# GpSimd's outer products behind the last token shift, and the pads of the next turn cleared inside the linear attention

## The chip, the cores and the metric

The kernel runs on one core of a Trainium2 chip. The metric is the device time of one launch in microseconds (us). Three runs of the kernel before the change took 1313.04 to 1314.56 us, with a median of 1314.02 us.

## The reference

The input x is [8, 256, 128] (eight sequences of 256 tokens with 128 channels), the context has the same shape. Four blocks follow each other, each added to the stream through a tanh gate:

```python
x = x + tanh(g_xattn[0]) * softmax_attention(layernorm(x), ctx)      # 16 heads of 8
x = x + tanh(g_ffn[0])   * local_transformer(layernorm(x))           # 2 layers
x = x + tanh(g_xattn[1]) * causal_linear_attention(layernorm(x), ctx)
x = x + tanh(g_ffn[1])   * experts(layernorm(x))                     # 32 experts, top 8, and a shared one
```

A layer of the local transformer computes attention over windows of 64 tokens and then a gated feed-forward. Both read "shifted" tokens: channels 64 to 127 come from the token before.

```python
def shift_token(t):                      # t is [batch, tokens, 128]
    t1, t2 = split(t, 2, axis=-1)
    return concatenate([t1, t2 shifted down by one token], axis=-1)
x = x + attention(shift_token(x)) @ wo
h = layernorm(shift_token(x)) * lg + lb
a, g = split(h @ w1 + b1, 2);  x = x + (a * gelu(g)) @ w2 + b2
```

The causal linear attention keeps, for each of 16 heads, a running sum over the tokens of the outer product of key feature and value (8 x 8), and divides the query's product with it by a running sum of the key features:

```python
Si = Si + outer(k, v);  Zi = Zi + k
out = (q @ Si) / (q * Zi + 1e-6)
```

## The kernel before

The sequences are handled in pairs, in four turns (`TURNS`). A turn has four token tiles of 128 (`T`), 512 tokens in all. Each of the engines has its own instruction list, written out by hand; the lists meet only at semaphores, and each engine works its own list strictly in order. A turn runs through `front` and `attention` (softmax attention), `local` (two layers) and `linear` (linear attention). The experts of turn i are worked on during the attention of turn i + 1, and at the end of the kernel for the last turn. Most temporary tensors share one SBUF tensor, `arena`, at column offsets, so a tensor can be written only once the last reader of what lay there before is done.

These places matter for the change:

- **The end of layer 1 of `local`.** TensorE's `output(1)` (L972) gives the attention's result of the second sequence. VectorE's `output_added(1)` adds it to the stream (L1777) and calls `shifted(1)`: two fp32 copies from SBUF to SBUF (L1617, L1618), the second of which raises `s_shifted`. TensorE then centres the shifted tokens (L631), ScalarE squares them (L1197), TensorE takes the variance (L635), ScalarE loads a function table (L1192) and takes logarithm and exponential (L1204, L1206), VectorE multiplies (L1522) and applies the affine step (L1772). Beside it TensorE runs `contracted(0)` (L1019), six matmuls of the second feed-forward product for the first sequence. Then come `hidden(1, c)` (L1012, twelve matmuls on the normalised tokens), `running(0)` (L854), and `contracted(1)` (L1019), whose result VectorE adds in `layer_added` (L1674, L1681). The same two lines handle the first sequence, between L1772 and the `times_gelu` instructions (L1791).
- **GpSimd's outer products (L587).** Four instructions, one to a token tile, each 128 x 1024 fp32, read the key features and values and write `outer`, which lies where the attention's `o_tok` and `oT` lay. They wait for the fourth `s_l_output`, i.e. for `output(1)` of layer 1. `running(0)` waits for the first of them.
- **GpSimd in `linear`.** Three additions (L595, L597, L599) for one token tile's numerator, then the bias `bog` onto the stream (L602), then, once the last normalised tokens of the turn are there (`s_normal`), the bias `bdg` (L604).
- **The pads.** At the head of a turn GpSimd clears the unused columns of the bf16 key stack (L557), clears the 2048 columns of the values `va` (L559), waits for that, and writes ones into two columns (L562). ScalarE's copy into `va` (L1228) and TensorE's transposes of the stack (L679) wait for `s_padded`. GpSimd's list has no break between turns: the pads of turn i + 1 follow the `bdg` addition of turn i.
- **The routing.** After the logits, ScalarE's exponential (L1422) releases VectorE's `+ 1` on 128 x 128 values (L1880), and from there VectorE works through the reciprocal (L1882), top 8 (L1885, L1888), the weights (to L1898) and then the splitting of the next turn's keys into three bf16 parts (L1526 to L1548), for which TensorE's transposes (L679) wait.

The SBUF ranges concerned are `stack` at columns 0 to 2047 of `arena`, `va` at 5376 to 7423, `outer` at 8192 to 12287, and `prod` (the products with the query) at 4096 to 6143.

Of the kernel before, what the change touches and what calls it, by code (L numbers as in the profile page):

```python
# [21 lines left out]
NB = 2  # L22
TURNS = B // NB
TPB = N // 128
T = NB * TPB
TOK = T * 128
H, DH = 16, 8
SLOT = 64
LH, LD, WIN = 8, 64, 64
LAYERS = 2  # L30
# [73 lines left out]
def flamingo(nc, a, out):  # L104

    with ExitStack() as ctx:
# [6 lines left out]
        def sem(name, per_turn=0):  # L113

            s = ctx.enter_context(nc.semaphore(name))
            PER_TURN[s.num] = per_turn
            return s
# [107 lines left out]
        def part(at, cols, tile=arena):  # L225
            return tile[:, at:at + cols]

        def square(m):

            return qk_sq[:, m % 2 + 2 * (m // (2 * T - 2)), :]  # L230
# [5 lines left out]
        stack = part(0, 2048).bitcast(BF16).rearrange("p (t h s) -> p t h s", t=T, h=H)  # L236
# [4 lines left out]
        va = part(5376, T * H * VW).rearrange("p (a e x) -> p a e x", e=2, x=VW)  # L241
# [83 lines left out]
        s_padded = sem("s_padded", 2)  # L325
# [20 lines left out]
        s_shifted = sem("s_shifted", 8)  # L346
# [26 lines left out]
        s_l_output = sem("s_l_output", 4)  # L373
# [24 lines left out]
        s_c_quotient = sem("s_c_quotient", 4)  # L398
# [26 lines left out]
        def flat(t):  # L425
            return t.rearrange("p t d -> p (t d)")
# [98 lines left out]
        @block.gpsimd  # L525
        def _(pool):
            for n, c in enumerate("qkv"):
                pool.dma_start(row[:, 128 * n:128 * n + 128],
                               a[f"L1_xattn_b{c}"].rearrange("(a n) -> a n", a=1).to_broadcast([3, 128])).then_inc(s_bias_rows, 16)
            pool.dma_start(row[:, 384:384 + E], a["L1_ffn_br"].rearrange("(a n) -> a n", a=1).to_broadcast([3, E]))\  # L530
                .then_inc(s_bias_rows, 16)

            pool.wait_ge(s_constants, 16)
            pool.wait_ge(s_bias_vectors, 16 * len(bias_loads))
            h2 = LD // 2
            for l in range(LAYERS):
                for t in range(TPB):
                    for k in range(2):
                        nc.gpsimd.tensor_tensor(rot[:, l, t, k, 0, :], rot_c[:, t, k, 0, :], qksc[:, l, k, :], ALU.mult)
                        nc.gpsimd.tensor_tensor(rot[:, l, t, k, 1, 0:h2], rot_c[:, t, k, 1, 0:h2],  # L540
                                                qksc[:, l, k, h2:LD], ALU.mult)
                        last = nc.gpsimd.tensor_tensor(rot[:, l, t, k, 1, h2:LD], rot_c[:, t, k, 1, h2:LD],
                                                       qksc[:, l, k, 0:h2], ALU.mult)
            last.then_inc(s_tables, 1)
            pool.wait_ge(s_tables, 1)
            pool.wait_ge(s_setup, SET)


            def pair_turn(i):

                xT = xTs[i % 2]

                def of(s, n):

                    return PER_TURN[s.num] * i + n

                nc.gpsimd.memset(stack[:, :, :, 51:SLOT], 0.0)  # L557

                nc.gpsimd.memset(va[:, :, :, :], 0.0).then_inc(s_padded, 1)  # L559
                pool.wait_ge(s_padded, of(s_padded, 1))  # L560
                for e in range(2):
                    last = nc.gpsimd.memset(va[:, :, e, 9 * e + DH:9 * e + DH + 1], 1.0)  # L562
                last.then_inc(s_padded, 1)

                pool.wait_ge(s_projection_out, of(s_projection_out, 2))
                nc.gpsimd.tensor_scalar(kf_min[:, :], flat(kf), 0.0, None, ALU.min).then_inc(s_c_k_min, 1)
                for l in range(LAYERS):
                    for m in range(2 * T):

                        pool.wait_ge(s_l_projection_out, of(s_l_projection_out, l * 3 * T + 3 * (m // 2) + m % 2 + 1))  # L570
                        tab = rot[:, l, (m // 2) % TPB, m % 2, 1, :].unsqueeze(1)
                        h2 = LD // 2
                        nc.gpsimd.tensor_tensor(qk_s[:, m, :, 0:h2], qk[:, m, :, h2:LD],  # L573
                                                tab[:, :, 0:h2].to_broadcast([128, LH, h2]), ALU.mult)
                        nc.gpsimd.tensor_tensor(qk_s[:, m, :, h2:LD], qk[:, m, :, 0:h2],  # L575
                                                tab[:, :, h2:LD].to_broadcast([128, LH, h2]), ALU.mult)\
                          .then_inc(s_l_sine, 1)
                        if m >= 2 * TPB:
                            if m < 2 * T - 2:
                                pool.wait_ge(s_l_sums, of(s_l_sums, l * 2 * T + m - 1))  # L580
                            raw = qk[:, m, :, :].rearrange("p h d -> p (h d)")
                            nc.gpsimd.tensor_tensor(square(m), raw, raw, ALU.mult).then_inc(s_l_squared_pool, 1)

                pool.wait_ge(s_l_output, of(s_l_output, NB * LAYERS))
                pool.wait_ge(s_c_k_feature, of(s_c_k_feature, 1))
                for t in range(T):
                    nc.gpsimd.tensor_tensor(  # L587
                        outer[:, t, :].rearrange("p (h a d) -> p h a d", h=H, a=DH),
                        kf[:, t, :].rearrange("p (h a) -> p h a", h=H).unsqueeze(3).to_broadcast([128, H, DH, DH]),
                        vc[:, t, :].rearrange("p (h d) -> p h d", h=H).unsqueeze(2).to_broadcast([128, H, DH, DH]),  # L590
                        ALU.mult).then_inc(s_c_outer, 1)

                pool.wait_ge(s_c_times_q, of(s_c_times_q, 4))
                p4 = prod[:, 1, :].rearrange("p (a d) -> p a d", d=DH)
                nc.gpsimd.tensor_tensor(p4[:, :, 0:4], p4[:, :, 0:4], p4[:, :, 4:8], ALU.add).then_inc(s_c_pool_sum, 1)  # L595
                pool.wait_ge(s_c_pool_sum, of(s_c_pool_sum, 1))
                nc.gpsimd.tensor_tensor(p4[:, :, 0:2], p4[:, :, 0:2], p4[:, :, 2:4], ALU.add).then_inc(s_c_pool_sum, 1)  # L597
                pool.wait_ge(s_c_pool_sum, of(s_c_pool_sum, 2))
                nc.gpsimd.tensor_tensor(nv[:, 1, :].unsqueeze(2), p4[:, :, 0:1], p4[:, :, 1:2], ALU.add).then_inc(s_c_pool_sum, 1)  # L599

                pool.wait_ge(s_normal, of(s_normal, 5 * NB))
                nc.gpsimd.tensor_scalar(xT[:, :], xT[:, :], bog[:, :], None, ALU.add).then_inc(s_bias_added, 1)  # L602
                pool.wait_ge(s_normal, of(s_normal, 6 * NB))
                nc.gpsimd.tensor_scalar(xT[:, :], xT[:, :], bdg[:, :], None, ALU.add).then_inc(s_bias_added, 1)  # L604

            for i in range(TURNS):
                pair_turn(i)
# [1368 lines left out]
```

## Time and profile before

| | |
|---|---|
| median of three runs | 1314.02 us |
| the profiled execution | 1314.08 us |
| its span, first to last instruction | 1312.3 us |
| mean granted TensorE clock | 0.894 of full |
| busy: TensorE, VectorE, ScalarE, GpSimd | 80%, 58%, 42%, 17% |

All times of rows come from the one profiled execution. A row of a timeline gives the start and the duration in us, engine, line of the kernel, operation, the tensors written and read, and in brackets how long the engine sat idle before and who ended that. The granted clock is a share of TensorE's full speed: 1.00 is 2.4 GHz and 0.50 is 1.2 GHz. The four turns start their work alike, about 321 us apart.

### The profile page before, as it was taken

What the parts mean: (1) busy time and instruction counts of PE and PEld (TensorE: products, weight loads), DVE (VectorE), ACT (ScalarE), POOL (GpSimd) and SP (SyncE); (2) the same over time, 40 slices, a digit from 0 to 9 for tenths busy, and PEclk for the clock granted to TensorE, in tenths of its full rate; (3) what the DMA queues carried; (4) which work ended last, traced back from release to release, by engine and by line L of the source; (5) the groups of instructions that cost most, each with busy time, mean ns of one, the idle gap of its engine ahead of it and who ended that gap; (6) DMA issues with size and microseconds to landing.
All of it is one profiled execution on the core that took longest, in us unless ns stands there. A gap on an engine that the chain in (4) does not pass through costs nothing.

```text
span 1312.3 us, 17245 instructions
## 1 busy us (share of the span) xinstructions
PE 1045.0 (80%) x6500; PEld 619.3 (47%) x6500; DVE 765.8 (58%) x1569; ACT 545.9 (42%) x1060; POOL 228.1 (17%) x248
## 2 busy tenths in 40 slices
PE   3877878866996888885799688777679878788788
PEld 3444646544342564653444356554434336556332
DVE  3646374365765737446585564745467564663566
ACT  3363454433443455433254436433325344634222
POOL 3013041220001305022000321312100041322100
PEclk9598989885997998987699799898779989998889
DMA  9020000001121000000012000000101200000021
GB/s 244 21 34 1 1 0 1 1 0 35 50 54 36 1 1 0 1 1 20 23 50 53 28 1 0 2 0 0 35 24 51 42 8 1 0 1 1 0 83 56
DMA packets 60866, 31.68 MB, mean 24 GB/s; under 512 B 38189, under 2 KB 51184, under 8 KB 60784
## 3 DMA queue, kind: packets, MB, share of 16 engines
q1 hardware_dynamic: 59684, 30.42, 8.6%
q8 instruction: 52, 0.85, 0.3%
q10 hardware_dynamic: 972, 0.16, 0.1%
q14 instruction: 30, 0.25, 0.1%
q0 software_dynamic: 128, 0.01, 0.0%
HBM read 28.02 MB, written 2.36 MB: 23 GB/s over the span
## 4 chain that ended last, share of the span: by engine, by line
PE 62%; DVE 24%; ACT 8%; issue 4%; DMA 1%; ACTq 0%; POOL 0%; DVEq 0%; SPq 0%
PE bank L843 5%; PE bank L1113 4%; PE bank L941 4%; PE bank L1106 4%; PE bank L1117 3%; PE bank L1012 3%; PE bank L901 3%; PE bank L927 3%; PE bank L766 2%; PE bank L972 2%; PE bank L631 2%; PE bank L723 2%; PE bank L942 2%; PE bank L751 2%; DVE mx L1721 2%
## 5 line engine op out<-in xcount | busy, mean ns | idle before, releaser
L573 POOL TENSOR_TENSOR arena<-arena,rot 128x256 f32<-128x256 f32 x64 | 51.0, 797 | 611.7 <-ACT arena L1309 611.7
L843 PE MATMUL bank<-w_qkv,hT 128*128 128x512 f32 x192 | 104.0, 688 | 24.4 <-DVE hT L1618 21.8
L1912 DVE SCALAR_TENSOR_TENSOR arena<-bank,vcol,wb 128x512 f32<-128x512 f32 x64 | 48.1, 751 | 87.2 <-ACT arena L1434 59.8
L1261 ACT ACTIVATE PT<-bank 128x512 f32<-128x512 f32 x128 | 69.5, 595 | 64.6 <-PE bank L751 64.3
L1592 DVE TENSOR_REDUCE mx<-bank 128x2 f32<-128x512 f32 x128 | 81.9, 684 | 13.4 <-PE bank L723 13.3
L1434 ACT ACTIVATE arena<-bank,vhalf 128x512 f32<-128x512 f32 (+1 forms) x68 | 46.7, 687 | 101.7 <-PE bank L1106 101.6
L1113 PE MATMUL bank<-nT,w_u 128*128 128x512 f32 x128 | 75.4, 673 | 4.5 <-DVE arena L1926 4.5
L1721 DVE TENSOR_REDUCE mx<-bank 128x2 f32<-128x384 f32 (+1 forms) x96 | 53.3, 597 | 41.7 <-PE bank L901 41.7
L1309 ACT ACTIVATE arena<-bank 128x512 f32<-128x512 f32 x64 | 37.9, 593 | 94.1 <-PE bank L843 94.0
L843 PEld LDWEIGHTS bank<-w_qkv,hT 128*128 128x128 f32 x192 | 40.8, 222 | 74.8 <-issue 54.8
L1366 ACT ACTIVATE PT<-bank 128x320 f32<-128x320 f32 x128 | 48.8, 433 | 64.9 <-PE bank L927 64.9
L1106 PE MATMUL bank<-nT,w_g 128*128 128x512 f32 x128 | 71.9, 644 | 0.2 <-DVE arena L1912 0.2
L941 PE MATMUL bank<-PT,lv 128*65 128x192 f32 x256 | 65.4, 337 | 5.5 <-ACT PT L1366 5.5
L1734 DVE RECIPROCAL rsum<-bank 128x4 f32<-128x4 f32 x64 | 11.5, 180 | 99.7 <-PE bank L955 99.0
L1553 DVE TENSOR_TENSOR arena<-arena,qk_in 128x512 f32<-128x512 f32 x64 | 49.8, 819 | 28.4 <-ACT qk_in L1296 28.4
L1117 PE MATMUL bank<-arena,w_d 128*128 128x512 f32 x120 | 63.9, 615 | 0.0
L1012 PE MATMUL bank<-nT,w 128*128 128x256 f32 (+1 forms) x192 | 50.4, 400 | 9.1 <-DVE nT L1772 9.1
L723 PE MATMUL bank<-arena,lq 64*128 64x256 bf16 x256 | 41.1, 308 | 20.2 <-DVE mx L1592 19.0
L587 POOL TENSOR_TENSOR arena<-kv_c 128x1024 f32<-128x1024 f32 x16 | 31.1, 1972 | 147.9 <-PE bank L972 147.9
L881 PE MATMUL bank<-cf,arena 128*128 128x128 f32 x256 | 38.6, 288 | 21.4 <-DVE arena L1553 21.4
L1926 DVE SCALAR_TENSOR_TENSOR arena<-bank,vcol,arena 128x512 f32<-128x512 f32 (+1 forms) x68 | 51.0, 751 | 7.1 <-PE bank L1113 4.8
L575 POOL TENSOR_TENSOR arena<-arena,rot 128x256 f32<-128x256 f32 x64 | 55.1, 860 | 0.0
(229 smaller groups left out, 2226.1 us busy)
## 6 DMA issues: line engine op xcount, KB each, us to landing
wb<-w_dram SPq DMA_DIRECT2D x128, 128.0 KB, 2.9
w_qkv<-in_L_ffn_wqkv SPq DMA_DIRECT2D x2, 768.0 KB
x_tok<-in_x SPq DMA_DIRECT2D x4, 256.0 KB, 3.1
c_tok<-in_ctx SPq DMA_DIRECT2D x4, 256.0 KB, 3.8
order_dram<-att SPq DMA_DIRECT2D x16, 64.0 KB, 4.1
x_tok<-order_dram SPq DMA_DIRECT2D x8, 128.0 KB, 2.1
out<-o_out SPq DMA_DIRECT2D x4, 256.0 KB, 2.3
w<-in_L_ffn_w SPq DMA_DIRECT2D x2, 341.0 KB
```

The source lines that it names most:

```text
L573: nc.gpsimd.tensor_tensor(qk_s[:, m, :, 0:h2], qk[:, m, :, h2:LD], tab[:, :, 0:h2].to_broadcast([128, LH, h2]), ALU.mult)
L575: nc.gpsimd.tensor_tensor(qk_s[:, m, :, h2:LD], qk[:, m, :, 0:h2], tab[:, :, h2:LD].to_broadcast([128, LH, h2]), ALU.mult)\
L723: last = mm(bank[3 + e][:, 256 * ps:256 * ps + 256], qS[r, p, 128 * t:128 * t + 128], kS[r, p, N * (t // TPB):N * (t // TPB) + N], start=p ...
L843: mm(bank[proj[n % 6]][:, :], hT[:, :, :].rearrange("p b n -> p (b n)")[:, 128 * t:128 * t + 128], w_qkv[:, l, INNER * part:INNER * part + ...
L941: mm(o[:, 0:192], lv[:, TPB * bb, h, :], P[:, 0:192], start=True, stop=True)
L1012: last = mm(bank[ffb[b][c]][0:w, N * half:N * half + N], w_1[:, l, at:at + w], nT[:, cols(b)], start=True, stop=True)
L1106: mm(bank[2][0:m, :], w, nT[:, :], start=True, stop=True).then_inc(s_e_gate, 1)
L1113: mm(bank[1][0:m, :], w, nT[:, :], start=True, stop=True).then_inc(s_e_up, 1)
L1117: mm(bank[0][:, :], w_d[:, n - 2, :], hm[:, (n - 1) % 2, :], start=False, stop=False).then_inc(s_e_down, 1)
L1261: A(PT[:, n % 4, :, :].rearrange("p a b -> p (a b)"), bank[5 + n % 2][:, :], ACT.Exp, scale=float(DH) ** -0.5).then_inc(s_a_exp, 1)
L1592: V.tensor_reduce(mx[:, t, 8 * e + 2 * pp:8 * e + 2 * pp + 2], bank[3 + e][:, :].rearrange("p (a k) -> p a k", a=2), AX_X, ALU.max).then_i ...
L1721: V.tensor_reduce(mx[:, TPB * bb + t, h0:min(h0 + 2 * per, H):2], bank[mring[n % 4]][:, 0:w * per].rearrange("p (h k) -> p h k", h=per), A ...
```

## The change

Two things are moved on GpSimd. The outer products wait for the eighth `s_shifted` of the turn (the second copy of the last token shift) instead of the fourth `s_l_output`. The pads of turn i + 1 are no longer written after turn i's last addition: the key stack's are cleared right behind the outer products of turn i, and the values' behind the `bog` addition, with a new wait for all four quotients of the linear attention (`s_c_quotient`). Only turn 0 still clears its pads at its head. The numbers of instructions and their shapes stay as they are.

```diff
--- before.py
+++ after.py
@@ -546,22 +546,29 @@
             pool.wait_ge(s_setup, SET)
 
 
-            def pair_turn(i):
-
-                xT = xTs[i % 2]
-
-                def of(s, n):
-
-                    return PER_TURN[s.num] * i + n
+            def stack_padded():
 
                 nc.gpsimd.memset(stack[:, :, :, 51:SLOT], 0.0)
 
+            def values_padded(i):
+
                 nc.gpsimd.memset(va[:, :, :, :], 0.0).then_inc(s_padded, 1)
-                pool.wait_ge(s_padded, of(s_padded, 1))
+                pool.wait_ge(s_padded, 2 * i + 1)
                 for e in range(2):
                     last = nc.gpsimd.memset(va[:, :, e, 9 * e + DH:9 * e + DH + 1], 1.0)
                 last.then_inc(s_padded, 1)
 
+            def pair_turn(i):
+
+                xT = xTs[i % 2]
+
+                def of(s, n):
+
+                    return PER_TURN[s.num] * i + n
+
+                if i == 0:
+                    stack_padded()
+                    values_padded(0)
                 pool.wait_ge(s_projection_out, of(s_projection_out, 2))
                 nc.gpsimd.tensor_scalar(kf_min[:, :], flat(kf), 0.0, None, ALU.min).then_inc(s_c_k_min, 1)
                 for l in range(LAYERS):
@@ -581,7 +588,7 @@
                             raw = qk[:, m, :, :].rearrange("p h d -> p (h d)")
                             nc.gpsimd.tensor_tensor(square(m), raw, raw, ALU.mult).then_inc(s_l_squared_pool, 1)
 
-                pool.wait_ge(s_l_output, of(s_l_output, NB * LAYERS))
+                pool.wait_ge(s_shifted, of(s_shifted, 2 * NB * LAYERS))
                 pool.wait_ge(s_c_k_feature, of(s_c_k_feature, 1))
                 for t in range(T):
                     nc.gpsimd.tensor_tensor(
@@ -589,6 +596,8 @@
                         kf[:, t, :].rearrange("p (h a) -> p h a", h=H).unsqueeze(3).to_broadcast([128, H, DH, DH]),
                         vc[:, t, :].rearrange("p (h d) -> p h d", h=H).unsqueeze(2).to_broadcast([128, H, DH, DH]),
                         ALU.mult).then_inc(s_c_outer, 1)
+                if i + 1 < TURNS:
+                    stack_padded()
 
                 pool.wait_ge(s_c_times_q, of(s_c_times_q, 4))
                 p4 = prod[:, 1, :].rearrange("p (a d) -> p a d", d=DH)
@@ -600,6 +609,9 @@
 
                 pool.wait_ge(s_normal, of(s_normal, 5 * NB))
                 nc.gpsimd.tensor_scalar(xT[:, :], xT[:, :], bog[:, :], None, ALU.add).then_inc(s_bias_added, 1)
+                if i + 1 < TURNS:
+                    pool.wait_ge(s_c_quotient, of(s_c_quotient, T))
+                    values_padded(i + 1)
                 pool.wait_ge(s_normal, of(s_normal, 6 * NB))
                 nc.gpsimd.tensor_scalar(xT[:, :], xT[:, :], bdg[:, :], None, ALU.add).then_inc(s_bias_added, 1)
```

## Rows read from the trace of the kernel before

**Rows 1.** The page: the chain that ended last, shares of the span by engine.

```profile
PE 62%; DVE 24%; ACT 8%; issue 4%; DMA 1%; ACTq 0%; POOL 0%; DVEq 0%; SPq 0%
```

**Rows 2.** The chain of waits in turn 0: start, length, what.

```profile
240.60 1.96 DVE hT L1618
...
248.08 3.27 PE bank L1012 x12
...
289.87 1.71 DVE arena L1880
```

**Rows 3.** Durations by line on VectorE: shortest/median/longest in ns, first and last start.

```profile
L1617 DVE COPY hT<-fT x32: 284/285/1686, 86.9 to 1201.8; 64x256 f32<-64x256 f32 x32
...
L1618 DVE COPY hT<-fT x32: 291/291/1949, 87.2 to 1203.5; 64x255 f32<-64x255 f32 x32
...
L1880 DVE TENSOR_SCALAR arena<-arena x4: 227/1702/1702, 289.9 to 1249.4; 128x128 f32<-128x128 f32 x4
...
L1772 DVE TENSOR_SCALAR nT<-nT,vcol x16: 411/414/414, 155.8 to 1209.8; 128x256 f32<-128x256 f32 x16
```

**Rows 4.** VectorE's timeline, end of layer 1 of turn 0.

```profile
238.45 0.42 DVE L1777 TENSOR_TENSOR fT<-fT,bank 128x256 f32<-128x256 f32 x1 [2.62 <-PE bank L972]
238.90 1.69 DVE L1617 COPY hT<-fT 64x256 f32<-64x256 f32 x1
240.60 1.95 DVE L1618 COPY hT<-fT 64x255 f32<-64x255 f32 x1
242.58 0.87 DVE L1791 SCALAR_TENSOR_TENSOR arena<-bank,vcol,arena 128x256 f32<-128x256 f32 x2
...
246.88 0.41 DVE L1772 TENSOR_SCALAR nT<-nT,vcol 128x256 f32<-128x256 f32 x1
...
254.40 0.48 DVE L1674 SCALAR_TENSOR_TENSOR fT<-bank,vcol,fT 128x256 f32<-128x256 f32 x1 [2.03 <-PE bank L1019]
```

**Rows 5.** GpSimd's timeline, turn 0: outer products, first addition, clearing of the values.

```profile
238.49 7.78 POOL L587 TENSOR_TENSOR arena<-kv_c 128x1024 f32<-128x1024 f32 x4 [36.92 <-PE bank L972]
...
268.61 1.27 POOL L595 TENSOR_TENSOR arena<-arena 128x512 f32<-128x512 f32 x1 [22.34 <-DVE arena L1826]
...
289.68 1.80 POOL L559 MEMSET arena<- 128x2048 f32 x1
```

**Rows 6.** The last turn, where no pads follow.

```profile
1249.35 0.23 DVE L1880 TENSOR_SCALAR arena<-arena 128x128 f32<-128x128 f32 x1 [1.03 <-ACT arena L1422]
```

**Rows 7.** VectorE's timeline: an instruction that reads two SBUF tensors.

```profile
268.69 1.74 DVE L1861 SCALAR_TENSOR_TENSOR ln_sq<-ln_sq,ln_r 128x512 f32<-128x512 f32 x1 [0.16 <-ACT ln_r L1409]
```

**Rows 8.** TensorE's timeline, turn 0.

```profile
233.67 1.13 PE L1012 MATMUL bank<-nT,w 128*128 128x256 f32 x4 [0.61 <-DVE nT L1772]
...
242.60 1.22 PE L631 MATMUL bank<-hT,cf 128*128 128x256 f32 x2 [3.33 <-DVE hT L1618]
...
245.31 2.77 PE L1019 MATMUL bank<-arena,w 128*128 128x256 f32 x6
...
252.90 1.46 PE L1019 MATMUL bank<-arena,w 128*128 128x256 f32 x6
```

**Rows 9.** Stretches: busy time by engine, granted clock, DMA share, GB/s.

```profile
242.50:249.00 6.50, 5.92 (x13) 4.31 (x14) 2.61 (x7) 3.75 (x5) 3.77 (x2) 0.50 0.00 0
107.00:111.00 4.00, 2.08 (x16) 1.36 (x13) 3.09 (x3) 2.92 (x7) 3.64 (x4) 1.00 0.00 0
299.10:320.50 21.40, 16.58 (x93) 11.41 (x93) 10.02 (x31) 8.35 (x9) 0.10 (x1) 0.50 0.17 50
```

**Rows 10.** ScalarE's timeline: the square of the centred tokens.

```profile
243.86 0.38 ACT L1197 ACTIVATE ln_sq<-bank 128x256 f32<-128x256 f32 x1 [4.08 <-PE bank L631]
```

**Rows 11.** Turn 1 on VectorE: first and last row of the same stretch.

```profile
559.61 0.42 DVE L1777 TENSOR_TENSOR fT<-fT,bank 128x256 f32<-128x256 f32 x1 [2.62 <-PE bank L972]
...
575.41 0.48 DVE L1674 SCALAR_TENSOR_TENSOR fT<-bank,vcol,fT 128x256 f32<-128x256 f32 x1 [2.03 <-PE bank L1019]
```

**Rows 12.** VectorE's timeline: the wait behind the last quotient, turn 0.

```profile
281.06 0.48 DVE L1855 SCALAR_TENSOR_TENSOR xT<-bank,tg,xT 128x256 f32<-128x256 f32 x1 [2.26 <-PE bank L1074]
```

More of the change, by code:

```diff
@@ L546, in _ @@
             pool.wait_ge(s_setup, SET)
+            def stack_padded():
+                nc.gpsimd.memset(stack[:, :, :, 51:SLOT], 0.0)
+            def values_padded(i):
+                nc.gpsimd.memset(va[:, :, :, :], 0.0).then_inc(s_padded, 1)
+                pool.wait_ge(s_padded, 2 * i + 1)
+                for e in range(2):
+                    last = nc.gpsimd.memset(va[:, :, e, 9 * e + DH:9 * e + DH + 1], 1.0)
+                last.then_inc(s_padded, 1)
             def pair_turn(i):
@@ L555, in of @@
                     return PER_TURN[s.num] * i + n
-                nc.gpsimd.memset(stack[:, :, :, 51:SLOT], 0.0)
-                nc.gpsimd.memset(va[:, :, :, :], 0.0).then_inc(s_padded, 1)
-                pool.wait_ge(s_padded, of(s_padded, 1))
-                for e in range(2):
-                    last = nc.gpsimd.memset(va[:, :, e, 9 * e + DH:9 * e + DH + 1], 1.0)
-                last.then_inc(s_padded, 1)
+                if i == 0:
+                    stack_padded()
+                    values_padded(0)
                 pool.wait_ge(s_projection_out, of(s_projection_out, 2))
```

## Prediction

> **What bounds the kernel now.** I read the chain that ended last first. TensorE holds 62% of it, VectorE 24%, ScalarE 8%, GpSimd 0% [rows 1]. So no GpSimd instruction can be shortened for profit; the change can pay only through what GpSimd does to others. The chain in order of time, at the two places where GpSimd's list is edited, shows VectorE: 1.96 us of it are the second copy of the last token shift, 1.71 us the addition of one to 128 x 128 values ahead of the routing [rows 2]. Third, I looked whether these are natural lengths. By line, the shift copies take 0.285 and 0.291 us in the median of 32, at most 1.686 and 1.949; L1880 takes 1.702 in three of its four executions and 0.227 in one [rows 3]. The reader should lay VectorE's and GpSimd's timelines side by side: the first copy starts at 238.90, 0.41 us after the outer products did, and lasts until 240.59; an outer product is 7.78 / 4 = 1.95 us, so the first ends at 240.44. The second copy lasts until 242.55, the second outer product ends at 242.38 [rows 4, 5]. Each copy waited for the outer product that was running, and then did its 0.15 us or so of work. L1880 starts at 289.87 under the memset of 289.68 to 291.48 and ends at 291.57 [rows 2, 5]; in the last turn no pads follow, and it takes 0.23 [rows 6]. Who is held up this way differs: two L1791 (one PSUM input, one SBUF input) took 0.87 together under the third outer product, 0.43 each against 0.48 alone for the like-formed L1674 [rows 4]; L1861 with two SBUF tensors took 1.74 under L595 and ended 0.55 after it [rows 5, 7].
>
> The last view is TensorE's. It idles 3.33 us for the shift [rows 8], and for the following 6.5 us it has the clock of 0.50, i.e. 1.2 GHz instead of 2.4 [rows 9]. Six L1019 matmuls take 2.77 there and 1.46 later at full clock [rows 8].
>
> **Part 1: the outer products wait for the shift.** The copies return to 0.285 and 0.291: (1.69 - 0.285) + (1.95 - 0.291) = 3.06 us, all of it on the chain. In turn 0 the shift then ends at 239.50 instead of 242.55. TensorE's idle time falls to about 0.3 us, and I expect the clock to stay at 1.00. From there:
>
> - The centring takes some 0.7 (half of 1.22 [rows 8], and a little since it starts an idle pipe) instead of 1.22: another 0.53.
> - From ScalarE's square at 243.86 to the end of the affine step at 247.29 are 3.43 us [rows 4, 10]. That stretch is ScalarE's and VectorE's (a table load lies in it, which hides TensorE's variance), so it stays. The affine step ends at 247.29 - 3.06 - 0.53 = 243.70.
> - Before, hidden(1, c) waited not for that but for TensorE's own slow contracted(0), until 248.08 [rows 2]. At full clock contracted(0) is over by 242.8, so hidden(1, c) starts at 243.71: 4.37 earlier. TensorE idles about 1 us ahead of it.
> - The twelve L1012 took 3.27 from 248.08 on, mostly at half clock. At full clock four take 1.13 with their start [rows 8], and eight more at under 1.46 / 6 = 0.24 each (the 1.46 holds the pipe's start once), some 1.7: 2.85 together. They end at 246.56 instead of 251.35, which is 4.79.
>
> What follows (running(0), contracted(1)) had the full clock before too and moves along. From L1777 to the last L1674 turn 0 took 254.40 - 238.45 = 15.95, so 11.16 remain; turn 1 took 575.41 - 559.61 = 15.80 and turns 2 and 3 the same within 0.02 [rows 4, 11]. The gains are 4.8 + 3 x 4.64 = 18.7 us.
>
> What is late next: the outer products start at 239.5 instead of 238.5 and end at 241.5, 243.4, 245.4 and 247.3. running(0) wants the first at 246.6, five us after it is done; the later ones are wanted later still, so the delay of 1.0 costs nothing. Under them lie now other VectorE instructions. L1674 and L1522 have one SBUF input like L1791: no cost. The first sequence's L1681 reads two SBUF tensors: it would start at 244.2 and wait until 245.4, ending at 245.7; the L1791 behind it wants to start at 245.4, and the third of these only at 247.05, so the 0.3 are gone before contracted(1) comes at 248.3. Cost 0; if that cover were gone, at most one outer product, 1.95 a turn. L1772 reads one SBUF tensor; its 0.413 for 256 columns [rows 3] against 0.285 for a copy of 256 and 0.227 for L1880's 128 say that it takes its columns singly, where those two take them in pairs; I take it as not held.
>
> The Trainium skill, "SBUF — State Buffer", section "Who interferes with whom", says that GpSimd and VectorE share one port pair exclusively and counts tensor_scalar among the operations that can claim it, as copies do. By that rule L1772 may be held as well, and the sum would be about 1299, a rival below; the duration above is what speaks for the other reading, and no row has L1772 beside GpSimd.
>
> **Part 2: the stack's pads behind the outer products.** 0.79 us of GpSimd at 247.3. VectorE then runs L1791 or is idle, and GpSimd's next work comes 20 us later. Cost 0; if a copy stood there, 0.8 a turn.
>
> **Part 3: the values' pads behind the bog addition.** In the old clock of turn 0 the last quotient is done at 278.8, 2.26 us before VectorE's next instruction at 281.06 [rows 12], so the memset of 1.80 and the ones, some 2.1 in all, fill that gap. And that instruction reads PSUM and one SBUF tensor: cost 0; if it were held, less than 0.2. If the quotient wait lasted longer, only the bdg addition is queued behind it, and its reader is the turn's very last addition, 60 us later. What goes is the memset under L1880: 1.702 - 0.227 = 1.475, three times, 4.4 us. VectorE is the only worker from there to the stack transposes of the next turn, so all of it counts; TensorE's idle time ahead of the transposes stays as long as it is, since the weights' transposes move too. Pads finished early release ScalarE's copy 0.7 sooner, off the chain: 0.
>
> **Sum.** 1314.08 (the profiled execution; the median is 1314.02) - 18.7 - 4.4 = 1291.0 us.
>
> **Rivals.**
>
> A. The clock falls all the same. TensorE idles three times in 4.4 us (0.3, 0.4, 1.0) and works 2.7. For it: the chip granted 0.50 after 3.33 us of idleness, and nothing shows how little would do. Against: from 107 to 111 TensorE was busy only 2.08 of 4 us and kept 1.00 [rows 9]. If the fall comes at the same work as before, a turn gains the 3.06 alone: 12.2 + 4.4, 1297.4. If it comes late, at hidden(1, c), 6.5 us at half clock cost 3.2 of the 4.7 and a turn gains 1.4: 1304. The Trainium skill, "TensorE: Matmul & The Clock Gate", section "What's actually happening", says that the activity is looked at in a rhythm of its own, independent of the kernel; by it the four turns could differ.
>
> B. L1772 is held by an outer product. It would start at 243.3, just ahead of the second one's end at 243.4: nearly free there, but if 0.2 later it waits until 245.4, and hidden(1, c) starts 2.0 later: 4 x 2.0 = 8, 1299.
>
> C. The clock also stays up at the next turn's front. From 299.1 to 320.5 it was at 0.50 throughout, with TensorE 16.6 us busy [rows 9]; some 7 us of that are its own stretch of the chain, so 3.5 a turn, three times: 1280.5. Against: the idle time in front of it keeps its length.
>
> D. The change doesn't do what it says: something else stretches the copies. Then only L1880's 4.4 come: 1309.7. Against: four turns with the same ends, and 28 short copies.
>
> E. Slower: GpSimd holds up every VectorE instruction that touches SBUF, one per outer product. Then the two L1791, L1522 and L1772 leave at 241.5, 243.4, 245.4 and 247.3, the affine step ends at 247.7 instead of 247.29, TensorE has idled 5 us and does the twelve L1012 at half clock in 5.2 instead of 3.27, and half of running(0) too: 3.3 a turn, 13.2 - 4.4, 1322.8. It decides from two held one-input instructions on. Against it stands the 0.87 of the L1791 pair.
>
> **How the numbers follow.** Forecast 60%, A 20%, B 8%, C 5%, D 3%, E 2%, and 2% for no change by causes that I don't see. The range of 1286 to 1303 holds the forecast with A and B but for A's last us; left out are C, D, E and the rest, some 15 in 100. The measurement can tell 0.2% (2.6 us) from no change. Faster by more: 0.95; within: 0.03; slower: 0.02.
>
> **What would show it.** L1617 and L1618 all at about 0.29, and the first outer product starting after the last of them; TensorE's idle time ahead of L631 under 0.5 us, and the clock at 1.00 from there to running(0): if it is 0.50, A. L1772 at 0.41: if longer, B. L1880 at 0.23 four times. L1681 of the first sequence near 1.5 us without delay behind it. From L1777 to the last L1674 11.2 us a turn. The prediction fails if the copies stay long, or if that stretch shrinks and the stretch behind it grows.

## The result

The changed kernel takes 1303.07 us in the median of six runs (1302.36 to 1304.45) against 1314.32 before: the ratio is 0.9916 with a 95% interval of 0.9904 to 0.9928. It is faster by 11 us, clear of noise and about half of the 23 forecast, and lies just outside the stated range (1303). The profiled execution took 1302.36 us, its span is 1300.6.

The shift copies and L1880 did what the prediction said, in all turns. Rows by line on VectorE in the changed kernel (L1629 and L1630 were L1617 and L1618, L1892 was L1880, L1784 was L1772; shortest/median/longest in ns); they answer to [rows 3]:

```profile
L1629 DVE COPY hT<-fT x32: 284/285/288, 86.2 to 1189.9; 64x256 f32<-64x256 f32 x32
L1630 DVE COPY hT<-fT x32: 291/291/293, 86.5 to 1190.2; 64x255 f32<-64x255 f32 x32
L1892 DVE TENSOR_SCALAR arena<-arena x4: 227/227/229, 290.9 to 1236.7; 128x128 f32<-128x128 f32 x4
L1784 DVE TENSOR_SCALAR nT<-nT,vcol x16: 412/414/2190, 156.7 to 1194.3; 128x256 f32<-128x256 f32 x16
```

The fourth line is the one that was not to be there: an affine step of 2.19 us. VectorE, GpSimd and TensorE at the end of layer 1 of turn 0 (L1686 and L1693 were L1674 and L1681, L1024 was L1012); the rows answer to [rows 4, 5, 8]:

```profile
240.57 0.29 DVE L1630 COPY hT<-fT 64x255 f32<-64x255 f32 x1
...
244.21 0.42 DVE L1534 TENSOR_TENSOR nT<-bank,ln_r 128x256 f32<-128x256 f32 x1 [2.45 <-ACT ln_r L1218]
244.67 2.19 DVE L1784 TENSOR_SCALAR nT<-nT,vcol 128x256 f32<-128x256 f32 x1
246.78 0.47 DVE L1686 SCALAR_TENSOR_TENSOR fT<-bank,vcol,fT 128x256 f32<-128x256 f32 x1
247.29 1.66 DVE L1693 SCALAR_TENSOR_TENSOR xT<-fT,tg,xT 128x256 f32<-128x256 f32 x1
...
240.94 7.73 POOL L594 TENSOR_TENSOR arena<-kv_c 128x1024 f32<-128x1024 f32 x4 [37.99 <-DVE hT L1630]
...
240.91 0.70 PE L643 MATMUL bank<-hT,cf 128*128 128x256 f32 x2 [0.27 <-DVE hT L1630]
242.62 1.46 PE L1031 MATMUL bank<-arena,w 128*128 128x256 f32 x6
246.91 4.54 PE L1024 MATMUL bank<-nT,w 128*128 128x256 f32 x12 [2.83 <-DVE nT L1784]
```

The reader should see three things. TensorE's idle time for the shift fell from 3.33 to 0.27 us, the centring took 0.70, contracted(0) 1.46: all at full clock and as worked out. The affine step started at 244.67, 0.13 us before the second outer product ended (240.94 + 2 x 1.93 = 244.80), and was held beyond that end: it waited for the end of the third as well, near 246.7. So TensorE idled 2.83 us a few steps later, and the twelve matmuls behind it took 4.54 where 2.85 were forecast. The clock says why, in two stretches of the changed kernel (the granted clock is the third number from the end):

```profile
244.00:246.80 2.80, 0.08 (x1) 0.00 (x0) 2.55 (x3) 1.46 (x2) 2.80 (x3) 1.00 0.00 0
246.90:251.20 4.30, 4.29 (x12) 3.19 (x13) 2.90 (x4) 0.95 (x2) 2.50 (x2) 0.61 0.00 0
```

Where the 11.72 us between the two profiled executions come from, by starts of instructions on VectorE (the stretch is from the last L1777, now L1789, of a turn to its last L1674, now L1686):

| piece | sum of its terms, us |
|---|---|
| up to the stretch of turn 0 | +1.36 |
| the stretch, 15.95, 15.80, 15.80, 15.78 became 14.70, 14.67, 14.70, 14.70 | -4.56 |
| from it to L1880, four times | +2.29 |
| L1880 to the end of the keys' splitting, three times | -4.45 |
| from there to the next turn's stretch: 260.85, 260.77, 260.80 became 256.46, 259.27, 259.36 | -7.33 |
| the end of the kernel | +0.97 |

Only the fourth line is as forecast. The second holds 4.6 of 18.7, and the fifth is in no term of the sum; where it lies is read under experiment 6. The first is not the edit's: that moment lies anywhere from 237.7 to 240.6 in the traces of this case, between kernels too that do not differ up to there.

### The profile page after: what moved, and what is told of

Read it like the earlier page. It is cut to its first block, busy times and chain, and to the rows that moved or that the text cites. A ratio compares the mean times of both kernels' runs of the same rounds, so it can differ in the third digit from the quotient of the medians.

```text
span 1300.6 us, 17245 instructions
## 1 busy us (share of the span) xinstructions
PE 1038.5 (80%) x6500; PEld 613.7 (47%) x6500; DVE 760.4 (58%) x1569; ACT 547.0 (42%) x1060; POOL 227.7 (18%) x248
## 4 chain that ended last, share of the span: by engine, by line
PE 62%; DVE 23%; ACT 9%; issue 4%; ACTq 0%; DMA 0%; POOL 0%; DVEq 0%
PE bank L855 5%; PE bank L1125 4%; PE bank L1118 4%; PE bank L953 4%; PE bank L1024 4%; PE bank L913 3%; PE bank L1129 3%; PE bank L939 3%; PE bank L778 2%; PE bank L643 2%; PE bank L984 2%; PE bank L735 2%; PE bank L954 2%; DVE mx L1733 2%; PE bank L763 2%
## 5 line engine op out<-in xcount | busy, mean ns | idle before, releaser
L1024 PE MATMUL bank<-nT,w 128*128 128x256 f32 (+1 forms) x192 | 55.1, 430 | 20.5 <-DVE nT L1784 20.5
```

Source lines behind the costliest of these rows:

```text
L1024: last = mm(bank[ffb[b][c]][0:w, N * half:N * half + N], w_1[:, l, at:at + w], nT[:, cols(b)], start=True, stop=True)
```

## Experiments

All times are medians; the kernel before was timed beside each (1313.8 to 1314.6). "Theory" and "rival" are meant as each expectation puts them. "The stretch" is the one of the table.

**1. Each part alone.** The outer products alone:

```diff
-                pool.wait_ge(s_l_output, of(s_l_output, NB * LAYERS))
+                pool.wait_ge(s_shifted, of(s_shifted, 2 * NB * LAYERS))
```

> The outer products wait for the shift as in the changed kernel; the pads stay at the head of the turn. If the two parts are independent, L1880 is back at 1.70 us in three turns and its stretch to the last stack memset at 8.9 instead of 7.4: the changed kernel's 1303.1 + 4.4 = 1307.5 us. The affine step of the second sequence should again be held for 2.19 us and the stretch from the last stream addition of the local attention to the last layer addition take 14.7. Rival: the pads' move cost something elsewhere (the stretch from the last layer addition to the routing is 0.3 to 0.9 longer in the changed kernel); then this one comes out at 1305 to 1306.

Measured: 1315.33 (1313.94 to 1320.46), ratio 1.0020 (1.0006 to 1.0033). In the profile the affine step is held for 2.19 again and the stretch is 14.69 or 14.70 in all turns, over one us shorter than before; and yet nothing is gained. Both theories fell: they had 1307.5 and 1305 to 1306. The ten executions of this one kernel lie in two groups: six at 1313.9 to 1315.4 with a mean granted clock of 0.897 to 0.900, four at 1319.4 to 1320.5 with 0.887 or 0.888. So the time of one and the same program moves by 5 us together with TensorE's clock.

The pads alone, as an edit of the changed kernel:

```diff
-                pool.wait_ge(s_shifted, of(s_shifted, 2 * NB * LAYERS))
+                pool.wait_ge(s_l_output, of(s_l_output, NB * LAYERS))
```

> Only the pads are moved; the outer products start with the attention's output as before. From the rows of before: 3 x 1.475 = 4.4 us less, 1309.9. Rival (the move also pays or costs between the turns, where the changed kernel gained 1.5 us a turn that no term of my sum holds): 1305.5 if all of that comes from the pads.

Measured: 1306.01 (1302.77 to 1308.70), ratio 0.9931 (0.9913 to 0.9948). That is 8.5 us and not 4.4; the rival's number fits. So the small part of the forecast did three quarters of the work, and the large part none by itself. One moved pad did hold something here: in turn 1 the affine step started 0.15 us after the stack's memset (L551), whose end came 0.63 later, and took 0.78. In turns 0 and 2 it started 0.12 before that end, with nothing queued behind the memset, and took its usual 0.41.

**2. The hold taken away, in two ways.** The outer products wait for the affine step instead:

```diff
-                pool.wait_ge(s_shifted, of(s_shifted, 2 * NB * LAYERS))
+                pool.wait_ge(s_l_affine, of(s_l_affine, NB * LAYERS))
```

> The changed kernel, but the outer products wait for the last affine step of the turn (s_l_affine) instead of the shift. Theory: in the changed kernel the affine step ran into an outer product and was held (2.19 us instead of 0.41), TensorE idled 2.83 us, its clock fell and twelve L1012 took 4.54. Here the affine step takes 0.41, the clock stays at 1.00, L1012 x12 takes about 2.9, the first outer product ends some 2 us after the affine step, ahead of running(0): the stretch is 14.7 - 1.78 - 1.65 = 11.3 and the time 1303.1 - 13.7 = 1289.4. Rival (the clock falls even without the hold, by the short idle times): L1012 stays at 4.5, stretch 12.9, time 1296. Second rival (running(0) now waits for the first outer product): idle time on TensorE in front of L866's first matmul, up to 1 us a turn, 1293.

Measured: 1301.34. The stretch is 11.23, as the theory has it, the affine step 0.41, the twelve matmuls 2.86. But the time hardly moved. Its VectorE and TensorE rows, a little later:

```profile
251.38 1.74 DVE L1693 SCALAR_TENSOR_TENSOR xT<-fT,tg,xT 128x256 f32<-128x256 f32 x1
...
253.18 0.80 PE L643 MATMUL bank<-xT,cf 128*128 128x256 f32 x2 [1.92 <-DVE xT L1693]
253.77 1.92 PE L866 MATMUL bank<-arena,cf 128*128 128x512 f32 x2
```

The outer products now ran from 244.98 to 252.85, and the last of them held the second sequence's L1693 (two SBUF inputs) for 1.26 us. TensorE idled 1.92, the granted clock from 253.10 to 256.00 was 0.59, and L866 took 1.92 for what takes 1.02 at full clock. Of the 3.5 us won in the stretch 3.1 were lost right behind it: L1880 (here L1892) came 39.2 after the last L1686 instead of 36.1.

The affine step reads PSUM, and the outer products stay where the change put them:

```diff
-                            normal(2 + l, b, 4 - 3 * b, nT)
+                            normal(2 + l, b, 4 - 3 * b, bank[4 - 3 * b])
...
-                            V.tensor_scalar(nT[:, cols(b)], nT[:, cols(b)], ...
+                            V.tensor_scalar(nT[:, cols(b)], bank[4 - 3 * b][:, cols(b)], ...
```

> The changed kernel, with all outer products where they are, but the product ahead of the affine step is left in PSUM and the affine step reads it there, so that it has no SBUF tensor as input. Theory (the affine step is held because of how it reads SBUF): 0.41 us beside a running outer product, stretch 11.2, time 1303.1 - 13.9 = 1289.2, the same as with the later outer products. Rival (whatever writes SBUF or comes at that moment is held): 2.19 again and 1303.

Measured: 1289.41 (1288.91 to 1290.14), ratio 0.9806 (0.9791 to 0.9821): the theory's 1289.2. Its rows:

```profile
244.96 0.54 DVE L1784 TENSOR_SCALAR nT<-bank,vcol 128x256 f32<-128x256 f32 x1
...
245.55 2.86 PE L1024 MATMUL bank<-nT,w 128*128 128x256 f32 x12 [1.19 <-DVE nT L1784]
```

The affine step was under way while GpSimd's outer products ran (241.22 to 249.08), and was not held. It started 0.12 us before the end of the second, as in the changed kernel (0.13), in all four turns. The edit changes only where the multiplication ahead of it writes and where the step reads, so its reading of SBUF is the cause. TensorE's 1.19 us of idle time left the clock at 1.00 (245 to 251), which answers rival A.

**3. The clock's share.** contracted(0) of layer 1 is computed three times over:

```diff
+                            for again in range(3 if l == LAYERS - 1 and b == 0 else 1):
                                 for c, (c0, w) in enumerate(HCH):
```

> The changed kernel, with the six matmuls of contracted(0) of layer 1 done three times over (same operands, same result), so that TensorE works for 2.6 us more while it waits for the held affine step. Theory (of the 4.54 us of the twelve L1012 behind the hold, 1.7 are the clock, which fell because TensorE idled 2.83 us): idle time under 0.5 us, clock 1.00, L1012 x12 at 2.9, the stretch from the last stream addition to the last layer addition 14.7 - 1.65 = 13.05 and the time 1303.1 - 6.6 = 1296.5, with more work done. Rival (the half clock has another cause): the stretch stays at 14.7 and the time at 1303.

Measured: 1294.65, ratio 0.9847 (0.9832 to 0.9862), faster than the changed kernel by 8.4 us with 48 more matmuls. Its TensorE rows:

```profile
242.61 4.06 PE L1032 MATMUL bank<-arena,w 128*128 128x256 f32 x18
246.91 2.86 PE L1024 MATMUL bank<-nT,w 128*128 128x256 f32 x12 [0.24 <-DVE nT L1785]
```

The affine step is held as before and ends at the same time (246.86), and the twelve matmuls start at the same 246.91. They take 2.86 instead of 4.54: the 1.68 are the clock. The stretch is 13.01 (13.05 expected).

**4. How the hold works.** Each outer product as two instructions of half the columns:

```diff
-                    nc.gpsimd.tensor_tensor(outer[:, t, :] ..., ALU.mult).then_inc(s_c_outer, 1)
+                    for half in range(2):
+                        hs = slice(H // 2 * half, H // 2 * half + H // 2)
+                        last = nc.gpsimd.tensor_tensor(outer[:, t, :] ... [:, hs], ALU.mult)
+                    last.then_inc(s_c_outer, 1)
```

> The changed kernel with each outer product issued as two instructions of half the columns (0.98 us each by the rate of 1.95 for the whole). Theory (a held VectorE instruction waits until the GpSimd instruction that is running has ended, and no longer): the affine step takes 1.2 instead of 2.19, TensorE idles about 1.9 us instead of 2.83; with the clock kept the stretch is 14.7 - 1.0 - 1.65 = 12.05 and the time 1292.5, with the clock lost 13.7 and 1299. Rival (the hold lasts as long as GpSimd has work queued, whatever the size of its instructions): 2.19 or longer, 1303 or more.

Measured: 1290.89, ratio 0.9819 (0.9804 to 0.9834). The eight halves took 8.48 us, 1.06 each. The affine step took 0.56 instead of 2.19, and the half that ran when it started ended 0.41 after that start; L1693 took 0.78 instead of 1.66, and the stretch is 11.38. The theory stands, with more gain than it had (1292.5). That the hold lasts as long as GpSimd has work is refuted.

The affine step with constants (the layer norm's gain and shift left out):

```diff
-                            V.tensor_scalar(nT[:, cols(b)], nT[:, cols(b)], vcol[...], vcol[...], ALU.mult, ALU.add)
+                            V.tensor_scalar(nT[:, cols(b)], nT[:, cols(b)], 1.0, 0.0, ALU.mult, ALU.add)
```

> The changed kernel with 1.0 and 0.0 written into the affine step in place of the two columns of learned factors; the layer norm's gain and shift of the local transformer are left out. Only durations are read. Theory (the affine step moves its columns in pairs like the shift copies, and its 0.413 us against their 0.285 is the fetch of its two factors): 0.29 us where GpSimd is idle, and still held beside the outer products. Rival (it takes its columns singly, as I said in the prediction): 0.41 everywhere.

Rows of that kernel, VectorE by line and in turn 0:

```profile
L1784 DVE TENSOR_SCALAR nT<-nT x16: 293/294/295, 157.4 to 1186.4; 128x256 f32<-128x256 f32 x16
...
244.44 0.29 DVE L1784 TENSOR_SCALAR nT<-nT 128x256 f32<-128x256 f32 x1
```

Where the step reads its two factors from SBUF it takes 0.414, with constants 0.294, like the shift copies' 0.285 to 0.291. So it takes its columns in pairs, and 0.12 of its duration are the factors. It was not held, against the expectation, though it started at the same moment as in the changed kernel: the second outer product ended at 244.57, 0.13 us after the step's start, in all four turns. The third then took 2.01 instead of 1.95. Only the factors differ, so they decide whether the step gets in between two outer products. A single execution took 1291.08.

**5. What the pads are worth.** The affine step from PSUM (the edit above) and the outer products behind the shift, with the pads' lines left as they were in the kernel before:

> The affine step from PSUM and the outer products behind the shift, but the pads left at the head of the turn as in the kernel before. It gives the pads' worth with the outer products in order. Theory (the pads cost VectorE 1.475 us three times, and beside that the half clock lasts longer at the head of the next turn, because TensorE idles 1.5 us more ahead of the transposes): the 1289.4 of the version with both + 4.4 + some 3 = 1297. Rival (only the 1.475 counts): 1293.8.

Measured: 1303.91 (1301.13 to 1307.72), against 1289.41: the pads cost 14.5 us, where both guesses had 4.4 to 7.6. 4.4 us are L1880's. The executions lie in two groups again, 1301.1 and 1302.0 with a mean clock of 0.906, 1305.9 and 1307.7 with 0.895 or 0.896, so 14.5 lies between some 12 and 17, and the traced execution is one of the shorter two. The rest shows in the granted clock. 24 us from the first of the key stack's transposes on, first with the pads at the head, then with the pads moved (both with the affine step from PSUM):

```profile
297.00:321.00 24.00, 17.78 (x97) 11.49 (x97) 10.91 (x33) 9.04 (x10) 1.50 (x1) 0.54 0.13 45
```

```profile
295.50:319.50 24.00, 17.22 (x105) 10.93 (x106) 13.06 (x36) 9.04 (x10) 1.49 (x1) 0.64 0.14 45
```

In the same 24 us TensorE got through 105 matmuls instead of 97. The kernel before shows 0.50 there [rows 9].

I took that for the effect of the 1.5 us for which TensorE waits for the routing weights, and gave it two matmuls in that time:

```diff
                         before["fill"](2)
+                        for _ in range(2):
+                            mm(bank[0][:, :], centre, cT[:, :], start=True, stop=True)
                         before["weights_turned"]()
```

> The version with the affine step from PSUM and the pads at the head of the turn (1303.9), and two matmuls of 512 columns more per turn in the 1.5 us for which TensorE waits ahead of the routing weights' transposes; their result is not used. VectorE's L1880 is still held for 1.48 us three times. Theory (of the 14.5 us by which the pads at the head are dearer, 4.4 are VectorE's, and the rest is the half clock, 24 us long instead of 3.4 + 10 to 14, that follows TensorE's 1.5 us of additional idle time): TensorE now works as long without a break as with the pads moved, the half clock breaks off as there, and the time is 1289.4 + 4.4 = 1294, at most 1297. Rival (the pads cost something else at the head): 1304 unchanged.

Measured: 1302.52, the granted clock at the head 0.53. The rival is right: TensorE's idle 1.5 us are gone, and the time is not; they are not the cause. The same idea at the longer wait, four such matmuls ahead of the stack's transposes, pads moved and affine step from PSUM:

```diff
                         before["weights_turned"]()
+                        for _ in range(4):
+                            mm(bank[0][:, :], centre, cT[:, :], start=True, stop=True)
```

> The version with the affine step from PSUM, and four matmuls of 512 columns more per turn, behind the transposes of the routing weights and ahead of those of the key stack, into a PSUM bank that nothing uses there; their result is not used. TensorE idled 3.7 us at that place and then had the half clock for 14 to 17 of the next 25 us. Theory (the half clock at the head of a turn comes from that idle time, and the head is partly bound by TensorE): clock 1.00 there and about 2 us less a turn for three turns, 1289.4 - 6 = 1283. Rival (the head is bound by VectorE and ScalarE): 1289 unchanged, or up to 1 us a turn more where the additional matmuls delay the transposes, 1292.

Measured: 1284.46 (1280.91 to 1285.25), ratio 0.9770 (0.9752 to 0.9789), the fastest of all. The clock in the 24 us is 0.71, and not 1.00. And with three more in the linear attention:

```diff
                     running(3)
+                    pe.wait_ge(s_c_times_q, of(s_c_times_q, 4))
+                    for _ in range(3):
+                        mm(bank[7][:, :], centre, nT[:, :], start=True, stop=True)
```

> As the first kernel of this set, and three more matmuls of 512 columns a turn in the linear attention, behind the last running sum, where TensorE idled 2.9 us and its clock then was at one half for 10 us; their result is not used. Theory: the half clock behind that place goes or is shorter, TensorE is busy for some 5 us of those 10, half of them on the chain: 1 to 2 us a turn less than the first kernel, 1277. Rival (short idle times of 0.5 to 1.4 us that follow there bring the clock down all the same): no more than 0.5 us a turn, 1281 to 1283.

Measured: 1284.97. The clock from 272 to 283 went from 0.56 to 0.69, and the time did not move: the rival, and even less than it had. What follows there is VectorE's.

**6. A known length added.** One SBUF to SBUF copy of 1024 columns more at the head of turns 1 to 3:

```diff
+                    if before:
+                        for dst in (qk_sq[:, 2:4, :], ...)[:1]:
+                            V.tensor_copy(dst, qk_sq[:, 0:2, :])
                     dve.wait_ge(s_projected, of(s_projected, 1))
```

> The changed kernel, and at the head of turns 1 to 3, where VectorE alone is on the chain, one SBUF to SBUF copy of 1024 columns more (about 0.69 us by the rate of the shift copies), into a tensor that is free there. Theory of the sum (what is added to the chain is added to the time): 3 x 0.69 = 2.1 more, 1305.1. Theory of steps (the turns fall in with the moments at which the clock is granted, and their length comes out near 314.1, 317.4 or 320.9 us, as in all runs so far): the turn stays at 317.4 and the time at 1303, or goes to 320.9 and 1313.

Two of them, and four (into other free tensors):

> As before with two such copies, 1.4 us a turn. Sum: 1303.1 + 4.1 = 1307.2, turns of 318.8. Steps: turns of 317.4 or 320.9, never 318.8; 1303 to 1304 or 1312 to 1314.

> As before with four such copies, 2.75 us a turn. Sum: 1303.1 + 8.3 = 1311.4, turns of 320.2. Steps: turns of 320.9, 1313.

Two on the version with the affine step from PSUM:

> The version with the affine step from PSUM (1289.4, turns of 311.6 to 314.1) with two such copies. Sum: 1293.5. Steps: turns of 314.1 or 317.4; 1290 to 1291 or 1299 to 1301.

| kernel | added a turn, us | time | more than without | the three turns' lengths |
|---|---|---|---|---|
| changed kernel | 0 | 1303.07 | | 314.94, 317.27, 317.46 |
| one copy | 0.60 | 1307.46 | 4.4 | 319.99, 318.24, 317.24 |
| two | 1.20 | 1314.81 | 11.7 | 320.92, 321.06, 320.70 |
| four | 2.40 | 1323.28 | 20.2 | 324.28, 324.27, 324.26 |
| affine step from PSUM | 0 | 1289.41 | | 311.60, 314.12, 313.45 |
| with two | 1.20 | 1300.44 | 11.0 | 316.60, 318.06, 317.35 |

The added length is read from VectorE's timeline, from the start of L1880 to that of the last instruction of the keys' splitting (7.42, 8.02, 8.62, 9.82); a turn's length is the difference of two starts of the stretch. The theory of the sum fell in all four: a microsecond at this place costs 2.4 to 3.3 (4.4 / 1.8, 11.7 / 3.6, 20.2 / 7.2 and 11.0 / 3.6). The theory of steps had 1312 to 1314 for two copies (1314.8) and 1299 to 1301 for the last kernel (1300.44), but its lengths don't hold: 318.24 and 318.06 lie between them, and four copies went past its 320.9. The two theories were both too simple; what stands is the factor.

A good part of the factor can be read at one place of the head: from the last instruction of the keys' splitting (L1548, now L1560) to the first of the queries' (L1526, now L1538). VectorE waits there while TensorE transposes the key stack and projects the queries. The two instructions and the stretch between their starts, first before, then changed:

```profile
298.76 0.22 DVE L1548 MEMSET arena<- 128x192 bf16 x1
...
307.25 0.42 DVE L1526 CAST arena<-bank 128x256 bf16<-128x256 f32 x1 [7.69 <-PE bank L703]
...
298.76:307.25 8.49, 7.83 (x42) 5.45 (x42) 0.80 (x3) 3.88 (x4) 0.00 (x0) 0.50 0.42 125
```

```profile
298.29 0.22 DVE L1560 MEMSET arena<- 128x192 bf16 x1
...
304.62 0.42 DVE L1538 CAST arena<-bank 128x256 bf16<-128x256 f32 x1 [5.54 <-PE bank L715]
...
298.29:304.62 6.33, 5.67 (x42) 4.15 (x42) 0.79 (x3) 3.88 (x4) 0.00 (x0) 0.73 0.50 167
```

The same 42 matmuls take 8.49 us at a granted clock of 0.50 and 6.33 at 0.73, though TensorE idles 3.75 us ahead of them in both. In the three heads of each trace this piece is:

| kernel | the piece in its three heads, us |
|---|---|
| before; outer products alone; pads at the head with the affine step from PSUM | 8.5 in all |
| changed; the affine step from PSUM; outer products behind the affine step, or in halves | 6.3 to 6.4 in all |
| pads alone | 8.49, 6.34, 8.49 |
| one copy more | 8.49, 6.27, 8.49 |
| two, four copies; two on the affine step from PSUM; TensorE kept busy | 8.5 in all |
| two matmuls ahead of the weights' transposes | 8.49, 8.08, 8.08 |
| four matmuls ahead of the stack's | 5.80 in all, clock 1.00 |

So 6.45 of the 7.33 us in the fifth line of the result's table lie here, and 6.5 of what the pads cost with the affine step from PSUM. Two copies cost their own 3.6 and 6.4 here, one copy its own 1.8 and 4.2, between the profiled executions. With a microsecond less or more ahead of this piece, TensorE's clock came back in it or did not.

## Why the prediction was wrong

**What held.** Which instructions were held up, by which, and that the moves free them; L1880's 1.475 us, three times; TensorE's idle time for the shift, the times of the centring and of contracted(0); L1681 of the first sequence (1.66 against "near 1.5"); the start of running(0) well after the first outer product; nothing held by the moved pads in the changed kernel. And the clock stays up once only short waits are left: 11.37 and 11.38 for the stretch in the two versions without the long hold, where the forecast had 11.16.

**The step that failed** is the affine step, L1772: "it takes its columns singly [...]; I take it as not held". It takes them in pairs. I read 0.413 against 0.285 as the rate, and 0.12 of it was the fetch of two factors, shown by the version with constants. The trace of before had no row that told the two apart, and the rule quoted there, of "SBUF — State Buffer" in the Trainium skill, section "Who interferes with whom", counts tensor_scalar among the operations that can contend with GpSimd. The trace agrees with it: 2.19. I put 8% on it.

**Rival B had the mechanism and the wrong price twice.** It called a start just ahead of an outer product's end nearly free. The step started 0.13 us before the end and lost a whole further outer product; with constants it started as early and lost nothing, so it is the 0.12 for its factors that made it too late. And it priced the hold at 2.0 us of lateness without what rival A says of idleness: the hold (1.78) made the idle time of 2.83 that brought the clock down, another 1.68. 3.46 us a turn, 13.8 in all, which is what the version with the affine step from PSUM gets back (13.7). Two rivals that I had kept apart were one.

**The pads' term was mis-sized.** 4.4 us were exact for the instruction and too small for the kernel: alone the move gave 8.5, on the changed kernel's outer products 12.3 (1315.33 against 1303.07), on the freed ones 14.5. The step that failed is the sentence "VectorE is the only worker from there to the stack transposes of the next turn, so all of it counts", as if nothing behind the transposes could change. TensorE's idle time ahead of them did stay, at 3.75 us; but the clock came back under them, worth 2.15 us a turn, and the copies show that a microsecond there is worth 2.4 to 3.3. Rival C was near to it with 3.5 a turn, but on other grounds: the clock did not stay up throughout, it came back for a part.

**Luck.** The version with the affine step from PSUM takes 1289.4, close to the forecast's 1291, but not by the forecast's terms: with the pads left at the head it gains 9.9 (1303.91 against 1313.83), where 18.7 were forecast for the outer products, and the pads then bring 14.5 instead of 4.4. Two errors nearly cancel.

**Point by point for the outer products.** 18.7 forecast, 4.6 delivered in the stretch. Of these, alone, nothing reached the time. In the changed kernel 2.3 were given back before L1880. TensorE's dense work ahead of the routing had its half clock longer, first before, then changed:

```profile
283.40:286.00 2.60, 2.34 (x11) 1.73 (x9) 0.00 (x0) 1.39 (x4) 0.00 (x0) 0.99 0.00 0
```

```profile
283.40:286.00 2.60, 2.60 (x9) 2.08 (x8) 0.00 (x0) 0.84 (x3) 0.00 (x0) 0.62 0.00 0
```

11 matmuls against 9 in the same time, at a start of this stage that differs by 0.1 us.

**What stays open.** Why TensorE's clock comes back under the key stack's transposes in some heads and not in others, of one kernel even (turn 1 and not turns 0 and 2 with the pads alone): the piece shows that it does and what it is worth, and no run here shows what decides it. Giving TensorE work in its idle 1.5 us did not bring it. Nor does the piece hold everything: of the 21.4 us between the profiled executions, four copies cost their own 7.2, 6.4 in the piece and 9.6 farther on in the turns. And the version with TensorE kept busy had 0.53 from 296 to 320 and 8.49 in the piece, and still had turns of 314.1, 314.1 and 316.4 us: it gained in the stretch and 3.2 between it and L1880. That the outer products alone gained nothing is read only in part: the profiled execution, at 1319.4, is of the slower-clocked group.

## What to carry to other kernels

An instruction freed from another engine's hold starts sooner, and the next one in its list may then be the one that runs into the hold: look at everything that the two engines do at the new times, and let the critical engine read PSUM there or cut the other's instructions small. A duration is a rate and a fixed part, and one size can't tell them apart. Where TensorE's clock falls and rises with its idle times, price a wait by the idle time that it makes, and check a sum by adding a known length at the same place before trusting it.

## What was not expected of the hardware

A VectorE instruction on SBUF, with its factors in SBUF too, that started 0.13 us before the end of a GpSimd instruction was not let in between that one and the next: 2.19 us; started as early, but with constants, it was (0.29), and with its factors, but nothing queued behind the GpSimd instruction, it took its usual 0.41. The same length added at one place cost 2.4 to 3.3 times itself, in four kernels. And not every GpSimd instruction holds. In the last turn of the kernel before, L1880 ran beside the addition of a column in 0.23 [rows 6], which itself took 0.07 longer than in the other turns:

```profile
1248.41 1.63 POOL L604 TENSOR_SCALAR xT<-xT,bdg 128x512 f32<-128x512 f32 x1 [12.42 <-DVE nT L1522]
```

Where L1880 started only 0.19 us before that addition's end, in the last turn with the outer products alone and with the pads alone, it took 0.27 or 0.28. A memset (L559) held the same instruction for 1.48, and an outer product held the copies for as long as it ran.
